# Input norms of the second attention and the second mixture made in the tail of the stage in front

## The chip, the cores and the metric

The kernel runs on the 8 cores of one Trainium2 chip. Every core works on its own 2 of 16 sequences (512 tokens of 128 channels), with no exchange between cores. The time is the device time of the slowest core in microseconds (us); of the kernel before it is 516.81 us, median of 3 runs (516.77 to 516.88). A core has five engines: TensorE (PE in the rows; PEld is its weight load), VectorE (DVE), ScalarE (ACT), GpSimd (POOL) and SyncE (SP, which only issues DMAs here). Each runs its own list of instructions in order, and they wait for one another by semaphores.

## What is computed

Four layers, each an attention and a feed-forward part, each followed by a residual sum and a layer norm. Only the neighbourhood of the change matters here:

```
x = layernorm(x + L0_attn(x))
x = layernorm(x + L0_ffn(x))      # first mixture, "f0": 8 experts, router is a small MLP
x = layernorm(x + L1_attn(x))     # second attention, "a1"
x = layernorm(x + L1_ffn(x))      # second mixture, "f1": 2 shared and 8 routed experts, sigmoid router
x = layernorm(x + L2_attn(x))     # selective scan, "m2"
...

L1_attn(x):  h = layernorm(x) * ln_scale + ln_bias;  c = h @ w_down;  q, k, v = c @ w_up ...
             out = softmax(q k / sqrt(64)) v @ w_out + x
L1_ffn(u):   experts see  u * rsqrt(mean(u*u) + 1.19e-7) * g   (g: one gain for shared, one for routed)
             experts = gelu(xn @ W1 + b1) @ W2 + b2
             scores = sigmoid(u @ centroids); the 2 best of 8, divided by the sum of all scores
             out = u + shared + gated routed
```

So the input of a1 is normalised twice (the layer norm after f0, then a1's own with scale and bias), and so is that of f1 (the layer norm after a1, then a root-mean-square norm). A layer norm's output has mean 0 and a variance v/(v+eps), where v is the variance of its input; the second norm's factor is a function of v too.

## The kernel before

**Layout.** X holds the 512 tokens as 4 tiles of 128 tokens x 128 channels. XH and XL hold the turned copy (channels x tokens) as a high part rounded to fp32r and the low rest; a product with them is three matmuls (`mm3`, L62 to L64: high x high, low weights x high, high weights x low). PSUM is eight banks of 128x512.

**Stages.** Each stage (a0, f0, a1, f1, m2, f2, a3, f3) is one program piece for all engines (`run`). The next piece begins on an engine when all engines have ended the one before; after f0 the semaphores are cleared as well and there is a barrier. Weights of the next stage are loaded and split ahead, in the piece in front (`ahead`). The order in each engine's list is written out by hand.

**A stage's end.** `Tail` (L65 to L118) ends one sequence: VectorE takes statistics of the output in PSUM (`dve_stats`, L284 to L293), GpSimd raises the variance to the power -1/2 (L109), VectorE normalises into X (L98), TensorE turns X into PSUM (L118), ScalarE rounds it into XH (L113), VectorE subtracts for XL (L104). The first mixture doesn't turn its output (`turned=False`).

**Start of the second attention.** Its statistics are taken from X again (L1637), then the power (L1357), normalisation (L1640), transposes (L1462), scale and bias by `tensor_scalar` (L1645), rounding (L1390), subtraction (L1649), and then the first matmuls, which make the latents (L1470). Meanwhile TensorE runs fillers: `keep_running` (L274) issues matmuls of zeros into a bank that nobody reads, 32 and then 11 here.

**Start of the second mixture.** The router's matmuls (L965) run from XH and XL. VectorE takes statistics of X (L1141 to L1144), GpSimd the power (L862), VectorE normalises (L1149), TensorE turns (L1016) between 20 and 5 fillers, ScalarE rounds with the gain (L900), VectorE subtracts (L1137, `rms_low`), for each of the two gains. ScalarE computes the sigmoid (L891) and VectorE chooses the experts: `choose_first`, `choose_second` (L1092 to L1095) and `set_gates` (L1098 to L1106), small chained instructions, all before the first hidden unit.

**Hidden units.** A mixture goes over units k (f1: 10 experts of 4, so 40). For each, TensorE makes the hidden bank (L950, L951, L954), ScalarE applies Gelu (L905), VectorE or every fourth time ScalarE rounds (L1165, L914), VectorE subtracts (L1174), and TensorE multiplies outward three units later (`outward`, LAG = 3, L62 to L64). Four hidden banks are in flight. Gates are turned by TensorE at unit GT (L973), kept by ScalarE (L917), their low part is made by VectorE (`low_gates`, L1110), and from unit 8 on the gate of each expert is spread over a bank (`gate`, L984).

## Time and profile before

| | |
|---|---|
| median of 3 runs | 516.81 us |
| the profiled execution: its own time | 516.67 us |
| its span (first to last instruction, core 7, the slowest) | 514.9 us |
| spans of the 8 cores | 507.9 to 514.9 us |
| busy: TensorE, VectorE, ScalarE, GpSimd | 86%, 77%, 47%, 41% of the span |

A row of the timeline gives start, busy time, engine, line, operation, what is written and read, how many instructions were merged, and in brackets the idle time of the engine before it and what ended it. Starts are in us from the span's start. Several merged instructions overlap in part: the time is that of the group. The granted clock is a fraction of 2.4 GHz, so 0.50 is 1.2 GHz.

### The profile page before, as it was taken

What the parts mean: (1) busy time and instruction counts of PE and PEld (TensorE: products, weight loads), DVE (VectorE), ACT (ScalarE), POOL (GpSimd) and SP (SyncE); (2) the same over time, 40 slices, a digit from 0 to 9 for tenths busy, and PEclk for the clock granted to TensorE, in tenths of its full rate; (3) what the DMA queues carried; (4) which work ended last, traced back from release to release, by engine and by line L of the source; (5) the groups of instructions that cost most, each with busy time, mean ns of one, the idle gap of its engine ahead of it and who ended that gap; (6) DMA issues with size and microseconds to landing.
All of it is one profiled execution on the core that took longest, in us unless ns stands there. A gap on an engine that the chain in (4) does not pass through costs nothing. (4 is left out here: it accounts for less than half of the span.)

```text
span 514.9 us, 6946 instructions; the slowest of 8 cores (507.9 to 514.9 us)
## 1 busy us (share of the span) xinstructions
PE 444.6 (86%) x2361; PEld 324.0 (63%) x2361; DVE 395.3 (77%) x782; ACT 240.9 (47%) x423; POOL 212.1 (41%) x198
## 2 busy tenths in 40 slices
PE   8979789788999999989999963988777999987892
PEld 6757556666888898867777721322255777765572
DVE  5897567567888865388888669999768688768794
ACT  2350945035344535277776257555315666432330
POOL 2782115225445441523554342777611465223131
PEclk9797989898999999999999965799997899997998
DMA  6820200220000000117220130000011130000000
GB/s 167 217 98 1 83 1 1 76 99 0 1 1 2 2 1 22 59 32 158 88 86 1 58 87 0 0 2 0 1 53 70 41 108 0 0 2 1 1 2 20
DMA packets 10876, 21.16 MB, mean 41 GB/s; under 512 B 3060, under 2 KB 5720, under 8 KB 10776
## 3 DMA queue, kind: packets, MB, share of 16 engines
q1 hardware_dynamic: 10376, 18.72, 11.8%
q0 software_dynamic: 320, 1.84, 1.6%
q8 instruction: 19, 0.31, 0.2%
q10 hardware_dynamic: 144, 0.15, 0.1%
q14 instruction: 17, 0.14, 0.1%
HBM read 20.44 MB, written 0.26 MB: 40 GB/s over the span
## 5 line engine op out<-in xcount | busy, mean ns | idle before, releaser
L1174 DVE TENSOR_TENSOR f_hl<-bank,f_hh 128x512 fp32r<-128x512 f32 x92 | 63.1, 688 | 7.8 <-PE bank L64 3.5
L857 POOL TENSOR_TENSOR f_w_l<-f_w_in,f_w_h 128x1024 fp32r<-128x1024 f32 (+1 forms) x19 | 41.1, 2163 | 52.6 <-ACT f_w_h L883 52.6
L274 PE MATMUL bank<-still 128*128 128x256 bf16 x421 | 55.7, 291 | 3.5 <-PEq L268 2.1
L1165 DVE CAST f_hh<-bank 128x512 fp32r<-128x512 f32 x66 | 45.5, 689 | 14.4 <-ACT bank L905 9.5
L274 PEld LDWEIGHTS bank<-still 128*128 128x128 bf16 x421 | 43.3, 104 | 12.4 <-issue 3.8
L1828 POOL TENSOR_TENSOR m_hc<-m_h,m_cs 128x512 f32<-128x512 f32 x32 | 40.6, 1270 | 25.0 <-DVE m_h L1986 25.0
L870 POOL TENSOR_TENSOR f_acc<-f_acc,f_tmp 128x512 f32<-128x512 f32 x20 | 25.8, 1289 | 55.6 <-DVE f_tmp L1125 55.4
L62 PE MATMUL bank<-f_hh,f_w_h 128*128 128x512 f32 x92 | 41.8, 454 | 5.7 <-DVE f_hl L1174 4.2
L1910 PE MATMUL bank<-m_hc,idF 128*128 128x512 f32 x64 | 38.5, 698 | 8.6 <-POOL m_hc L1828 8.5
L1368 POOL TENSOR_TENSOR a_up_in<-a_up_in 128x256 f32<-128x256 f32 x32 | 24.0, 761 | 49.4 <-DVE a_up_in L1663 49.2
L905 ACT ACTIVATE bank<-bank 128x512 f32<-128x512 f32 x52 | 30.0, 583 | 29.2 <-PE bank L954 29.0
L1986 DVE TENSOR_TENSOR_SCAN m_h<-bank,m_dbu 128x512 f32<-128x512 f32 x32 | 38.6, 1210 | 0.0
L64 PE MATMUL bank<-f_hl,f_w_h 128*128 128x512 f32 x92 | 36.9, 402 | 0.0
L63 PE MATMUL bank<-f_hh,f_w_l 128*128 128x512 f32 x92 | 36.8, 400 | 0.0
L905 ACT ACTIVATE bank<-bank,f_b 128x512 f32<-128x512 f32 x40 | 26.2, 659 | 15.0 <-PE bank L954 14.2
L1866 ACT ACTIVATE bank<-m_delta,m_a 128x510 f32<-128x510 f32 x32 | 22.1, 690 | 23.8 <-DVE m_h L1986 23.6
L1550 PE MATMUL bank<-a_va,a_pt 128*128 128x65 f32 x256 | 30.9, 275 | 0.0
L1550 PEld LDWEIGHTS bank<-a_va,a_pt 128*128 128x128 f32 x256 | 29.8, 192 | 0.9
L1400 ACT ACTIVATE a_pt<-bank 128x512 f32<-128x512 f32 x32 | 18.7, 595 | 24.1 <-PE bank L1535 24.1
L1910 PEld LDWEIGHTS bank<-m_hc,idF 128*128 128x128 f32 x64 | 10.7, 204 | 29.1 <-POOL m_hc L1828 26.0
L62 PEld LDWEIGHTS bank<-f_hh,f_w_h 128*128 128x128 f32 x92 | 17.7, 193 | 17.1 <-DVE f_hl L1174 7.3
L1674 DVE TENSOR_REDUCE a_negm<-bank 128x2 f32<-128x512 f32 x32 | 22.0, 688 | 6.0 <-PE bank L1509 5.5
(391 smaller groups left out, 1137.3 us busy)
## 6 DMA issues: line engine op xcount, KB each, us to landing
f_w_in<-in_f_w SPq DMA_DIRECT2D x19, 512.0 KB, 4.3
a_up_in<-in_a_up SPq DMA_DIRECT2D x5, 512.0 KB, 8.3
f_w_in<-in_f_w SPq DMA_DIRECT2D x8, 256.0 KB, 4.6
m_sel<-in_m_sel POOLq DMA_DIRECT2D x1, 1024.0 KB, 10.4
f_sel<-in_f_sel POOLq DMA_DIRECT2D x3, 256.0 KB, 7.6
a_fw_in<-in_f_w SPq DMA_DIRECT2D x1, 576.0 KB, 4.7
a_cs<-in_a_cs SPq DMA_DIRECT2D x2, 256.0 KB, 7.4
a_wout<-in_a_wout SPq DMA_DIRECT2D x1, 512.0 KB, 10.9
```

Of the source, the lines that this page charges most:

```text
L62: nc.tensor.matmul(out, wh, xh, start=start, stop=False)
L63: nc.tensor.matmul(out, wl, xh, start=False, stop=False)
L64: return nc.tensor.matmul(out, wh, xl, start=False, stop=stop)
L274: self.nc.tensor.matmul(bank[:, 0:T], self.still[:, 0:P], self.still[:], start=True, stop=True)
L857: pool.tensor_tensor(w_l[:, e % WR, :], w_in[:, e % RAW, :], w_h[:, e % WR, :].bitcast(F32), ALU.subtract).then_inc(w_low, 1)
L905: act.activation(hidden, hidden, act_fn, bias=b1[:, k:k + 1] if biases else 0.0).then_inc(h_act, 1)
L1165: v.tensor_copy(hh[:, k % HR, :], hidden).then_inc(h_high, 1)
L1174: v.tensor_tensor(hl[:, k % HR, :], hidden, hh[:, k % HR, :].bitcast(F32), ALU.subtract).then_inc(h_split, 1)
L1550: m = nc.tensor.matmul(out, pt[:, n % NP, k * T + t * P:k * T + (t + 1) * P], va[:, k, h, :], start=(k == 0), stop=(k == KC - 1))
L1828: pool.tensor_tensor(hc[:, q % RC, :], h[:, q % RH, :], cs[:, n % 2, :], ALU.mult).then_inc(hc_done, 1)
L1910: nc.tensor.matmul(ps[bY[k]][:], self.idF[:], hc[:, q % RC, :], start=(n == 0), stop=(n == NST - 1)).then_inc(sum_done, 1)
L1986: v.tensor_tensor_scan(h[:, q % RH, :], dA[q % RA], dbu[:, q % RD, :], 0.0, ALU.mult, ALU.add).then_inc(h_done, 1)
```

## The change

`Tail` gets `next_eps` and `next_x`. With them it also makes the next stage's normalised input: a second variance `v*(1+eps2) + eps2*eps` from the same statistics, one power over both, and two more normalisations per sequence from PSUM into `next_x`.

- f0 (`latent=True`): its tail makes a1's input, turned twice into two banks, scaled and rounded by ScalarE (Identity with scale and bias) from one, scaled and subtracted by VectorE from the other. a1 starts with its latent matmuls from XH and XL. The fillers of the tail go from 18 to 16 + 8, the 32 + 11 of a1's start are gone.
- a1: its tail makes f1's root-mean-square input, turned into bank 5 at the end; the fillers after it go from 8 to 5. f1 starts with the rounding from that bank; its statistics, power, normalisation, transposes and 20 + 5 fillers are gone, 8 fillers are put before the first outward unit.
- f1: `choose_second` moves behind unit 0, `set_gates` behind unit 1; the rounding and subtraction for the second gain move behind units 3 and 4 (the subtraction was behind unit 1); GT goes from 4 to 5.
- A one-column Sigmoid on ScalarE, whose result nobody reads, stands in a1 before its last wait but one.

```diff
     def dve_stats(self, dve, link):
...
+        ins = self.prog.norm_stats(link, y, self.st, self.mv, self.ve[:, 0:KC], KC, LN_EPS)
+        if self.next_eps is not None:
+            ins = self.nc.vector.tensor_scalar(self.ve[:, KC:], self.mv[:, :, 1], 1.0 + self.next_eps, self.next_eps * LN_EPS,
+                                               ALU.mult, ALU.add)
+        ins.then_inc(self.ve_done, 1)
...
+    def dve_next_norm(self, dve):
+        dve.wait_ge(self.rs_done, 1)
+        for t in range(KC):
+            m = self.nc.vector.tensor_scalar(self.next_x[:, t, :], self.out_ps[:, t * D:(t + 1) * D], self.mv[:, t, 0:1],
+                                             self.rs[:, KC + t:KC + t + 1], ALU.subtract, ALU.mult)
+        m.then_inc(self.next_done, 1)
...
@@ mixture
-        GT = 6 if router == "mlp" else 4
+        GT = {"mlp": 6, "sigmoid": 5, "logits": 4}[router]
...
-                if rms:
-                    pool.wait_ge(sse, 1)
-                    pool.tensor_tensor(rs[:], ve[:], self.mhalf[:, 0:NTILE], ALU.pow).then_inc(rrs, 1)
...
+                def rms_high(g):
+                    if g:
+                        act.wait_ge(rl_done, g)
+                    act.activation(RH[:, g, :], ps[bG][:], ACT.Copy, scale=gains[:, g:g + 1]).then_inc(rh_done, 1)
+                if rms:
+                    rms_high(0)
                 if router != "mlp":
                     score()
...
+                    if rms and k == 3:
+                        rms_high(1)
...
+                    if latent:
+                        act.wait_ge(tail[s].xt_ps, 1)
+                        act.activation(self.XH[:, s * T:(s + 1) * T], act_turn[s][:, 0:T], ACT.Identity, bias=self.latent_ln[:, 1:2],
+                                       scale=self.latent_ln[:, 0:1]).then_inc(tail[s].xh_kept, 1)
...
-                if rms:
-                    self.keep_running(ps[bO[1]], 20)
-                    pe.wait_ge(rn_done, 1)
-                    for t in range(NTILE):
-                        m = nc.tensor.transpose(ps[bG][:, t * P:(t + 1) * P], xn[:, t, :], self.idF[:])
-                    m.then_inc(rnt_ps, 1)
-                    self.keep_running(ps[bO[1]], 5)
...
+                    if rms and k == LAG:
+                        self.keep_running(ps[bO[1]], 8)
...
+                self.keep_running(ps[bH[0]], 16)
+                for s in range(S):
+                    if latent:
+                        pe.wait_ge(tail[s].next_done, 1)
+                        for bank in (act_turn[s], dve_turn[s]):
+                            for t in range(KC):
+                                m = nc.tensor.transpose(bank[:, t * P:(t + 1) * P], tail[s].next_x[:, t, :], self.idF[:])
+                        m.then_inc(tail[s].xt_ps, 1)
+                    else:
+                        tail[s].pe(pe)
+                self.keep_running(ps[bH[0]], 8)
...
-                    for t in range(NTILE):
-                        m = v.tensor_scalar(xn[:, t, :], self.X[:, t, :], rs[:, t:t + 1], None, ALU.mult)
...
-                if router != "mlp":
+                if router == "logits":
                     choose_second()
-                if rms:
-                    set_gates()
...
-                    if rms and k == 1:
+                    if rms and k == 4:
                         rms_low(1)
...
-                    if router == "mlp" and k == 1:
+                    if k == {"mlp": 1, "logits": -1, "sigmoid": 0}[router]:
                         choose_second()
-                    if k == {"mlp": 2, "logits": 0, "sigmoid": -1}[router]:
+                    if k == {"mlp": 2, "logits": 0, "sigmoid": 1}[router]:
                         set_gates()
...
+                def latent_in(s):
+                    dve.wait_ge(tail[s].xt_ps, 1)
+                    link(v.tensor_scalar(hf[s][:], dve_turn[s][:, 0:T], self.latent_ln[:, 0:1], self.latent_ln[:, 1:2],
+                                         ALU.mult, ALU.add))
+                    dve.wait_ge(tail[s].xh_kept, 1)
+                    v.tensor_tensor(self.XL[:, s * T:(s + 1) * T], hf[s][:], self.XH[:, s * T:(s + 1) * T].bitcast(F32),
+                                    ALU.subtract)
+                if latent:
+                    tail[0].dve_next_norm(dve)
+                    tail[0].dve_norm(dve)
+                    tail[1].dve_next_norm(dve)
+                    latent_in(0)
+                    tail[1].dve_norm(dve)
+                    latent_in(1)
+                    return
...
@@ latent_attention
                 ahead(act)
+                act.activation(self.act_pad[:], self.mhalf[:, 0:1], ACT.Sigmoid)
                 turned(LAST_TURNS[1])
                 tail[1].act(act)
...
-                self.keep_running(ps[bMISC], 32)
-                pe.wait_ge(xn_done, 1)
...
-                self.keep_running(ps[bMISC], 11)
...
                 tail[1].pe(pe)
-                self.keep_running(ps[bQK[0]], 8)
+                for s in range(S):
+                    pe.wait_ge(tail[s].next_done, 1)
+                    for t in range(KC):
+                        nc.tensor.transpose(ps[bRMS][:, (s * KC + t) * P:(s * KC + t + 1) * P], tail[s].next_x[:, t, :], self.idF[:])
+                self.keep_running(ps[bQK[0]], 5)
```

## Rows read from the trace of the kernel before

**Rows 1.** The page: granted TensorE clock in 40 equal slices, in tenths.
```profile
PEclk9797989898999999999999965799997899997998
```

**Rows 2.** Cores, of the slowest: span and mean granted clock.
```profile
core 7: 514.9 us, clock 0.931
```

**Rows 3.** Timeline, the first mixture's tail, core 7.
```profile
94.07 2.13 PE L274 MATMUL bank<-still 128*128 128x256 bf16 x18
...
94.44 0.71 POOL L109 TENSOR_TENSOR f_rstd<-f_var,mhalf 128x2 f32<-128x2 f32 x1 [2.31 <-DVE f_var L293]
...
96.07 0.73 DVE L98 TENSOR_SCALAR X<-bank,f_meanvar,f_rstd 128x128 f32<-128x128 f32 x2 [0.15 <-POOL f_rstd L109]
```

**Rows 4.** Timeline, the second attention's start.
```profile
98.33 5.32 PE L274 MATMUL bank<-still 128*128 128x256 bf16 x32 [2.13 <-PEq L268]
...
99.90 1.01 POOL L1357 TENSOR_TENSOR a_rs<-a_ve,mhalf 128x4 f32<-128x4 f32 x1 [3.86 <-DVE a_ve L293]
...
103.49 0.60 PE L1462 MATMUL bank<-idF,a_pt 128*128 128x128 f32 x4
...
104.13 0.99 DVE L1645 TENSOR_SCALAR a_pt<-bank,a_ln 128x256 f32<-128x256 f32 x2 [2.07 <-PE bank L1462]
...
105.15 0.88 DVE L1649 TENSOR_TENSOR a_hl<-a_pt,a_hh 128x256 fp32r<-128x256 f32 x2
...
105.63 0.39 PE L62 MATMUL bank<-a_hh,a_wdh 128*128 128x256 f32 x1 [0.34 <-DVE a_hl L1649]
```

**Rows 5.** Windows: stretch, busy us by engine, then granted clock, DMA share, GB/s.
```profile
98.00:100.00 2.00, 1.67 (x11) 1.30 (x12) 1.42 (x10) 0.00 (x0) 0.10 (x1) 0.71 0.11 9
100.00:102.00 2.00, 2.00 (x11) 1.44 (x10) 1.06 (x4) 0.00 (x0) 0.91 (x1) 0.50 0.87 288
102.00:104.00 2.00, 2.00 (x19) 1.78 (x18) 0.06 (x1) 0.00 (x0) 0.00 (x0) 0.94 1.02 399
```

**Rows 6.** Timeline, the first reader of the weights loaded in this stage.
```profile
121.48 0.51 ACT L145 ACTIVATE a_absw<-a_fw_in 128x384 f32<-128x384 f32 x1
```

**Rows 7.** Timeline, the second attention's tail.
```profile
209.48 0.60 ACT L1415 ACTIVATE a_up_in<-bank 128x512 f32<-128x512 f32 x1 [3.02 <-PE bank L1569]
...
212.45 0.72 POOL L109 TENSOR_TENSOR a_rstd<-a_var,mhalf 128x2 f32<-128x2 f32 x1 [1.47 <-DVE a_var L293]
213.21 0.73 DVE L98 TENSOR_SCALAR X<-bank,a_meanvar,a_rstd 128x128 f32<-128x128 f32 x2 [0.90 <-POOL a_rstd L109]
...
214.26 1.04 PE L274 MATMUL bank<-still 128*128 128x256 bf16 x8
```

**Rows 8.** Timeline, the second mixture's start.
```profile
215.57 1.28 ACT L891 ACT_TABLE_LOAD   x1 [0.72 <-PEq L245]
...
217.63 0.23 ACT L891 ACTIVATE f_te<-f_ta 128x32 f32<-128x32 f32 x1 [0.78 <-DVE f_ta L1075]
...
220.98 0.51 PE L950 MATMUL bank<-f_RH,f_w_h 128*128 128x512 f32 x1 [0.23 <-ACT f_RH L900]
...
221.71 0.18 DVE L1092 SCALAR_TENSOR_TENSOR f_ta<-f_s,f_te 128x32 f32<-128x32 f32 x1
...
222.53 1.28 ACT L905 ACT_TABLE_LOAD   x1
...
223.83 1.82 ACT L905 ACTIVATE bank<-bank,f_b 128x512 f32<-128x512 f32 x3
...
224.53 0.69 DVE L1165 CAST f_hh<-bank 128x512 fp32r<-128x512 f32 x1
...
226.00 0.50 PE L62 MATMUL bank<-f_hh,f_w_h 128*128 128x512 f32 x1 [1.59 <-DVE f_hl L1174]
...
231.20 0.68 DVE L1110 TENSOR_TENSOR f_gst<-bank,f_gst 32x512 fp32r<-32x512 f32 x1
...
233.61 0.50 PE L984 MATMUL bank<-f_gst,f_sel 64*128 64x512 f32 x1
```

**Rows 9.** Windows, a steady stretch of the second mixture.
```profile
240.00:260.00 20.00, 20.00 (x81) 14.55 (x80) 17.57 (x26) 15.25 (x24) 11.36 (x7) 1.00 0.35 115
```

More of the change, by code:

```diff
@@ L207, in build @@
             (a1_setup, a1_late_setup), a1 = self.latent_attention(a1_room)
-            f0_setup, f0 = self.mixture(f0_room, "mlp", ACT.Gelu, 0, 2, turned=False)
+            f0_setup, f0 = self.mixture(f0_room, "mlp", ACT.Gelu, 0, 2, latent=True)
             self.run(a0(self.load_x(a0_setup)), f0_setup, a1_setup, a1_late_setup)
@@ L696, in head_attention, with mixture @@
         return setup, main
-    def mixture(self, sb, router, act_fn, n_shared, ht, rms=False, biases=False, turned=True,
+    def mixture(self, sb, router, act_fn, n_shared, ht, rms=False, biases=False, latent=False,
                 high_by="scalar"):
@@ L933, in scalar @@
                 ahead(act, slice(1))
-                for s in range(S if turned else 0):
-                    tail[s].act(act)
+                for s in range(S):
[4 more added lines that the diff above has]
+                    else:
+                        tail[s].act(act)
             def tensor(pe, ahead):
@@ L1049, in tensor @@
                     turn_out(s, tmp[:, (NR - 1) % 2, :], True).then_inc(tail[s].y_ps, 1)
-                if turned:
-                    self.keep_running(ps[bH[0]], 16)
-                    for s in range(S):
+                self.keep_running(ps[bH[0]], 16)
[6 more added lines that the diff above has]
+                        m.then_inc(tail[s].xt_ps, 1)
+                    else:
                         tail[s].pe(pe)
-                self.keep_running(ps[bH[0]], 8 if turned else 18)
+                self.keep_running(ps[bH[0]], 8)
             def vector(dve, ahead):
@@ L1191, in vector @@
                     tail[s].dve_stats(dve, link)
+                def latent_in(s):
[5 more added lines that the diff above has]
+                                    ALU.subtract)
+                if latent:
+                    tail[0].dve_next_norm(dve)
[5 more added lines that the diff above has]
+                    return
                 for s in range(S):
                     tail[s].dve_norm(dve)
-                for s in range(S if turned else 0):
+                for s in range(S):
                     tail[s].dve_low(dve)
@@ L1387, in scalar @@
             def scalar(act, ahead):
-                for i in range(S):
-                    act.wait_ge(hf_done, i + 1)
-                    act.activation(hh[:, i * T:(i + 1) * T], hf[:, i * T:(i + 1) * T], ACT.Copy).then_inc(hh_done, 1)
                 for i in range(S):
@@ L1458, in tensor @@
                 issued = {"values": 0, "turns": 0}
-                self.keep_running(ps[bMISC], 32)
-                pe.wait_ge(xn_done, 1)
-                for t in range(NTILE):
-                    m = nc.tensor.transpose(ps[bPRE][:, t * P:(t + 1) * P], xn[:, t * P:(t + 1) * P], self.idF[:])
-                m.then_inc(xnt_ps, 1)
-                self.keep_running(ps[bMISC], 11)
                 for i in range(S):
-                    pe.wait_ge(hl_done, i + 1)
                     cols = slice(i * T, (i + 1) * T)
@@ L1736, in vector @@
                     if c == NORM0:
+                        tail[0].dve_next_norm(dve)
                         tail[0].dve_norm(dve)
@@ L1743, in vector @@
                 tail[1].dve_norm(dve)
+                tail[1].dve_next_norm(dve)
                 tail[1].dve_low(dve)
```

67 lines of the change are left out of this document (22 added, 45 removed).

## The prediction, made before the changed kernel was run

> **What bounds the kernel now.** I read the granted clocks of all cores first [rows 1, 2]: the time is that of core 7, span 514.9 us; its own execution took 516.67 us, so 1.8 us lie around the span, and it stands 0.14 us under the median of 516.81. The page's clock line shows TensorE at 2.4 GHz most of the time, with dips at stage boundaries. TensorE is busy 86% of the span; in the steady part of the second mixture it is busy 20.00 of 20 us [rows 9]. So work on VectorE, ScalarE or GpSimd in the middle of a stage is cheap, and what costs is where TensorE has nothing to do: the boundaries. I then read the timeline over the two boundaries that the diff touches. Every chain there is serial: statistics, power on GpSimd, normalise, transpose, round, subtract, first matmul. The reader is to see, in [rows 3, 4], that between the last statistics of the first mixture and the first real matmul of the second attention (L62, 105.63) TensorE runs only fillers (L274), and in [rows 7, 8] the same from 212.45 to 220.98, and then a stop of 1.59 us before the first outward matmul (226.00).
>
> **Boundary A, first mixture to second attention.** Removed from the attention's start: statistics of 4 tiles (98.33 on), the power of 128x4 (99.90, 1.01), 4 normalisations, the 4 transposes (103.49, 0.60), 2 scalings (104.13), 2 roundings, 2 subtractions (105.15), and 43 fillers. From TensorE's start (98.33) to its first real matmul (105.63) are 7.30 us [rows 4].
> Added in the mixture's tail, step by step from [rows 3]. One small instruction for the second variance per sequence: about 0.09 behind its like. The power becomes 128x4: 1.01 [rows 4] in place of 0.71. So GpSimd runs 94.53 to 95.54 and 95.60 to 96.61. VectorE is then one queue: four instructions for sequence 0 (0.36 apart, from the pair of 0.73 at 96.07), 95.58 to 97.03; two for sequence 1's new input to 97.75; scaling of sequence 0 (0.50, half of the 0.99 at 104.13) to 98.24; its subtraction (0.44, half of the 0.88 at 105.15) to 98.68; sequence 1's own norm (0.73) to 99.41; scaling and subtraction to 100.34. TensorE's fillers there, cut from 18 (2.13) to 16, end at 95.9; its 4 transposes (0.60) and ScalarE's rounding of sequence 0 (about as long as the subtraction, 0.44) lie under the two normalisations of sequence 1, those of sequence 1 under VectorE's queue from 97.75 to 99.41, so neither is on the path. VectorE ended at 96.80 before (96.07 + 0.73), so the tail grows by 3.54. Then the end of the program piece: 96.80 to 98.33 was 1.53 and stays. The first real matmul comes at 100.34 + 1.53 = 101.87 against 105.63: 3.76 gained.
> Price of the fillers. In [rows 5] TensorE was idle from 96.2 to 98.3; the clock then fell, 0.71, 0.50, 0.94 in three stretches of 2 us, or 3.4 us at 1.2 GHz, all of it under fillers, and was back for the real work. Those 32 fillers took 5.32 in place of 32 x 0.118 = 3.8 (0.118 is 2.13 / 18): such a fall costs a fully busy TensorE 1.5 us. After the change TensorE has only 8 transposes and 8 fillers between 96 and 101.9, and I expect the fall to meet the projections. They aren't all on the path (VectorE's products alternate with them), so between 0 and 1.5; I take 1.1, since the first 6 matmuls and the 4 of the first projection are wholly on it. If the fall comes twice, 3.0.
> The Trainium skill, "TensorE: Matmul & The Clock Gate" (Part 1), says that the throttled state is the default and activity releases it. The trace agrees with it: 0.50 at 100 to 102, 1.00 once the fillers had run. It speaks against removing fillers; by it alone the 1.1 could as well be the full 1.5, and the sum 512.6.
> The queues that move: SP's load of the fourth mixture's weights and the second mixture's loads begin 3.5 us later in absolute time, the reader (ScalarE's L145 at 121.48 [rows 6]) comes 2.7 earlier; the transfers fill 100 to 106 [rows 5], later 104 to 110, still 9 us ahead of 118.8. Nothing. A: 3.76 - 1.1 = **2.65 gained**.
>
> **Middle of the second attention.** Two more normalisations for sequence 0 (0.73) and a power longer by 0.3 stand among its last steps. Sequence 0's output is turned only at the last one, so I take nothing; at most 1.0, were VectorE the bound there.
>
> **Boundary B, second attention to second mixture.** The tail in front [rows 7]: variance +0.09, power 1.01 for 0.72, so normalise starts at 213.60 (was 213.21). TensorE's transposes of sequence 1 at 214.38, two of sequence 0 at once, two of sequence 1 once the new input is done (214.33 + 0.72 = 215.05), 5 fillers (0.13 each by the 8 in 1.04): end 216.0 against 215.30. Start of the next piece: 215.6 + 0.4 (if VectorE's end sets it) to + 0.7 (if TensorE's); I take 0.6, so 216.2.
> Then: ScalarE rounds from the ready bank at 216.2 (128x512, as the cast at 224.53: 0.7) to 216.9; VectorE subtracts (0.7) to 217.7; the router's 12 small matmuls (0.12 each, the fillers' pace) take 216.2 to 217.7; the first hidden unit runs 217.7 to 218.4. It began at 220.98 before: statistics, power, 4 normalisations and transposes are gone from this place. ScalarE: the sigmoid (0.23) at 218.0, its table (1.28 at 215.57) already loaded by the dummy in the attention's last wait (ScalarE idles 3.02 there, ahead of 209.48 [rows 7], and load and sigmoid are 1.5: nothing; without that cover 1.5). The Gelu table load follows at once, 218.2 to 219.5, because a load doesn't wait for what its function waits for: in [rows 8] the load of 215.57 runs two us ahead of its sigmoid at 217.63. The first Gelu starts at 219.5, not 223.83: 4.3 earlier, and VectorE's first cast at 220.2, not 224.53.
> "ScalarE: Activation LUTs" of the Trainium skill (What ACT_TABLE_LOAD costs) adds a drain of 1.38 to each switch. Here the load of 222.53 lasts 1.28 and the Gelu follows at 223.83, so the trace does not show it; with it the first Gelu would be at 220.9 and the sum 513.6.
> What is given back. Before, the choice of the second expert and the gates (221.71 to 224.53, 2.7 of work) lay under the table load; now they stand between the first hidden units on VectorE. Gates are needed for gate 0 at unit 8. VectorE finished the gates' low part at 231.20 + 0.68, 7.35 after its first cast. Now 2.7 of moved work and one more unit (GT is 5: 1.32) come before: 11.37 after 220.2 = 231.6, so gate 0 at 231.6 in place of 233.61. TensorE: the first split comes 1.4 after the first cast (226.00 against 224.53), so 221.65; two triples of matmuls, 0.70 each (226.00 to 233.61 holds ten and 4 transposes), to 223.05; then it waits for unit 1's split, which the second choice (half of the 2.7 and a little) moves to 224.5; eight triples and the transposes, 6.2, bring it to gate 0 at 230.7, where it waits 0.9 more. From there on it is the bound in both [rows 9], so its lead at gate 0 is what remains: **2.0 gained**, out of 4.3. Bounds: 0 if VectorE stays behind by more, 4.3 if the later units had slack to absorb it.
> The removal of 25 fillers against 8 new ones costs no clock, I take it: the page's clock line stays at 9 through the whole of slices 11 to 23, which hold this boundary [rows 1], and the new stops are of 1.5 at most.
>
> **Sum.** 2.65 + 2.0 = 4.65 gained. 516.67 - 4.65 = 512.0; with the 0.14 to the median, 512.2 us.
>
> **Rivals.**
> (1) TensorE's lead at gate 0 melts, VectorE stays the bound of the second mixture and B yields about 0: 516.8 - 2.65 = 514.2. For it: 2.7 of small serial instructions between units, and VectorE needs 0.68 eight times for four units, close to TensorE's pace. Against: 20.00 of 20 busy on TensorE.
> (2) No clock lost at A (a core on which the fall comes elsewhere sets the time), or VectorE catches up at B: 516.8 - 5.8 = 511.0, with both 508.7. For it: the product steps aren't bound by TensorE.
> (3) The other side: clock. Every fall of 3.4 us costs up to 1.5 under real work. The gross gain is 5.8; four falls more than before (two over the attention's thin start, two in the second mixture, whose start now has two stops) cancel it and five make 518.5. For it: the fall in the stretch from 98 [rows 5], after only 2 us of idleness. Against: fillers remain in both places, and the clock line shows no fall at B.
> (4) The change doesn't do what it says: the sigmoid's load stays at the second mixture's start. The rounding is then 1.28 later, the first Gelu about 1.0: 513.2.
>
> **Numbers.** Forecast 512.2 (own range 510.7 to 513.7) 0.52; rival 1 0.20; rival 2 0.14; rival 3 0.07; rival 4 0.07. Less than 0.2% (1 us) either way can't be told from no change. Range 509.3 to 515.3: it holds the forecast and rivals 1, 2 and 4 with about 1 us beyond rival 1, and leaves out rival 3 and both halves of rival 2 together. Faster 0.89 (all but rival 3 and a twentieth), same 0.05, slower 0.06.
>
> **What would show it.** Right: first L62-type matmul of the attention about 3.5 to 3.8 earlier than 105.63, with the clock at 0.5 over part of the first 4 us; one table load fewer between 215 and 224; first Gelu about 4 earlier relative to the tail's power; an idle of 1 to 1.5 on TensorE before outward unit 1 and one before gate 0. Wrong: a gap at the start of the attention larger than 1.6, a clock at 0.5 in the second mixture, or a gain at gate 0 that is no longer there at the mixture's end.

## The result, and the profile after

The changed kernel took 511.55 us (the median of 510.66 and 512.45) against 516.82 before: ratio 0.9898, 95% interval 0.9868 to 0.9928, so 5.3 us were gained where 4.65 had been forecast. Some executions are left out of every comparison here because the cores of one or both dies ran at a lower clock for long stretches (519.66 and 539.02 of the changed kernel), which leaves two each for the changed kernel and `b_only` and one for `pad_f1`.

The page of the changed kernel, its header and the clock line that answers to [rows 1]:

```profile
span 508.9 us, 6824 instructions; the slowest of 8 cores (504.2 to 508.9 us)
PEclk9797989988999999999999965799997999998996
```

The slowest core is now core 3, at 508.9; before it was core 7, at 514.9 [rows 2]. The profiled execution took 510.66, so 1.8 us lie around the span as before. Comparing the slowest core with the slowest core mixes the change with the luck of a core's clock, so the work below goes by intervals between marks that both kernels have. The marks: first statistics of the first mixture's tail; first latent matmul (L62); first rounding of a query half in the attention (ScalarE's a_QH); last statistics in the attention's tail; the second mixture's first router matmul; its first Gelu; its first cast; gate 0; its tail's first statistics; then the first statistics of m2's tail and of f2's tail, and the end of the last row that stores the output. Each interval is the difference of two starts in the timeline (the last one ends with that row).

| interval | before, core 7 | after, core 3 | after, all cores |
|---|---|---|---|
| statistics to latent matmul (A) | 12.25 | 8.19 | 8.18 to 8.20 |
| to first rounded query half | 4.88 | 5.59 | 5.42 to 5.88 |
| to the attention's last statistics | 100.81 | 101.22 | 100.04 to 101.22 |
| to the router's first matmul | 4.29 | 4.98 | 4.97, 4.98 |
| to the first Gelu | 8.22 | 3.28 | 3.28, once 3.68 |
| to the first cast | 0.70 | 0.76 | 0.76, 0.77 |
| to gate 0 | 9.08 | 13.41 | 13.23 to 13.58 |
| to the mixture's last part | 54.17 | 53.12 | 53.09 to 53.12 |
| the stage m2 | 88.27 | 88.39 | 87.54 to 88.41 |
| f2 | 74.78 | 73.22 | 71.75 to 73.90 |
| the rest | 60.86 | 60.66 | 60.06 to 60.66 |

Added up from the first mark on, core 3 is 5.49 us shorter than core 7 was (the other 0.5 of the 6.0 between the spans lies ahead of it), of which 3.85 lie in the first eight rows, the ones that the change touches, and 1.56 in f2, whose program is the same in both. Core 7 against core 7, the eight rows give 4.31. On the mean of the eight cores they give 3.69, and everything from the first mark on gives 3.98: the 5.3 of the slowest core is more than the change brought to a core on the mean.

Boundary A in the changed kernel, timeline of core 3 (start, busy us, engine, line, operation; in brackets the idle time before it), to be read against [rows 3, 4]:

```profile
93.99 2.00 POOL L124 TENSOR_TENSOR f_rstd<-f_var,mhalf 128x4 f32<-128x4 f32 x2 [2.38 <-DVE f_var L98]
...
95.04 0.73 DVE L113 TENSOR_SCALAR f_next_x<-bank,f_meanvar,f_rstd 128x128 f32<-128x128 f32 x2 [0.17 <-POOL f_rstd L124]
...
99.09 0.42 DVE L1210 TENSOR_TENSOR XL<-f_hf,XH 128x256 fp32r<-128x256 f32 x1
...
101.05 0.35 PE L62 MATMUL bank<-XH,a_wdh 128*128 128x256 f32 x1 [2.42 <-PEq L284]
...
106.64 0.42 ACT L1429 ACTIVATE a_QH<-a_up_in 128x256 fp32r<-128x256 f32 x1 [2.46 <-POOL a_up_in L1393]
```

VectorE is one queue from 95.04 to 99.51, the last subtraction ends it, and the first latent matmul follows 1.54 later: 1.53 had been carried over from before. TensorE stood idle for 2.42 ahead of it. The windows of the same core (stretch, busy us of PE, PEld, DVE, ACT, POOL, granted clock, DMA share, GB/s; compare [rows 5]):

```profile
98.00:100.00 2.00, 0.63 (x6) 0.32 (x4) 1.48 (x4) 0.36 (x1) 0.00 (x0) 1.00 0.00 0
100.00:102.00 2.00, 0.95 (x6) 0.98 (x7) 0.00 (x0) 0.00 (x0) 0.00 (x0) 0.89 0.00 0
102.00:104.00 2.00, 1.70 (x9) 1.41 (x8) 0.84 (x2) 1.02 (x2) 0.00 (x0) 0.50 0.48 64
104.00:106.00 2.00, 1.70 (x9) 1.50 (x10) 1.75 (x4) 0.17 (x1) 0.14 (x1) 0.76 0.97 370
...
212.00:214.00 2.00, 1.70 (x16) 1.42 (x14) 0.69 (x2) 0.69 (x1) 0.00 (x0) 1.00 0.15 25
214.00:216.00 2.00, 2.00 (x7) 1.64 (x8) 1.43 (x7) 1.41 (x2) 0.00 (x0) 0.54 0.96 354
216.00:218.00 2.00, 2.00 (x7) 1.60 (x6) 1.08 (x2) 1.43 (x3) 0.00 (x0) 0.60 0.36 145
...
240.00:260.00 20.00, 20.00 (x84) 15.32 (x84) 18.01 (x27) 14.96 (x24) 11.18 (x7) 1.00 0.34 114
```

The clock was 1.2 GHz from about 101.6 (0.89 over 100 to 102) through 104, now under real matmuls and no longer under fillers. It fell once more on this core from 214 to 218, where the forecast had seen no fall; that one lay where TensorE was ahead of the first Gelu. And in the steady stretch TensorE now begins 84 matmuls in 20 us where it began 81 [rows 9].

Boundary B, timeline of the same core, against [rows 7, 8]:

```profile
209.06 1.03 POOL L124 TENSOR_TENSOR a_rstd<-a_var,mhalf 128x4 f32<-128x4 f32 x1 [1.69 <-DVE a_var L98]
...
212.82 0.69 ACT L911 ACTIVATE f_RH<-bank,f_gains 128x512 fp32r<-128x512 f32 x1 [1.05 <-PEq L261]
...
214.58 0.23 ACT L906 ACTIVATE f_te<-f_ta 128x32 f32<-128x32 f32 x1 [1.07 <-DVE f_ta L1099]
...
214.82 1.28 ACT L921 ACT_TABLE_LOAD   x1
...
216.12 0.66 ACT L921 ACTIVATE bank<-bank,f_b 128x512 f32<-128x512 f32 x1
...
216.88 0.69 DVE L1177 CAST f_hh<-bank 128x512 fp32r<-128x512 f32 x1 [0.96 <-ACT bank L921]
...
221.54 0.18 DVE L1126 RECIPROCAL f_m<-f_m 128x4 f32<-128x4 f32 x1
221.58 2.37 POOL L875 TENSOR_TENSOR f_w_l<-f_w_in,f_w_h 128x1024 fp32r<-128x1024 f32 x1 [11.48 <-ACT f_w_h L898]
...
221.76 2.24 DVE L1127 TENSOR_TENSOR f_ta<-f_ta,f_m 128x32 f32<-128x32 f32 x1
...
224.03 0.27 DVE L1129 COPY f_G<-f_ta 128x32 f32<-128x32 f32 x2
...
224.35 0.63 PE L996 MATMUL bank<-idF,f_G 128*64 128x128 f32 x4 [1.45 <-DVE f_G L1129]
...
229.55 0.68 DVE L1134 TENSOR_TENSOR f_gst<-bank,f_gst 32x512 fp32r<-32x512 f32 x1
...
230.29 0.50 PE L1007 MATMUL bank<-f_gst,f_sel 64*128 64x512 f32 x1 [0.92 <-DVE f_gst L1134]
```

One table load is left here, and the first Gelu comes 3.28 after the stage's start in place of 8.22. Then stands a row that nobody had counted on: the multiplication of 32 gates per partition in L1127, whose like takes 0.19 elsewhere, lasts 2.24. It begins while GpSimd's L875 runs (221.58 to 223.95) and ends as that ends (224.00). Every core has one such row beside L875, and it isn't always the same instruction. Core 1:

```profile
220.94 2.38 POOL L875 TENSOR_TENSOR f_w_l<-f_w_in,f_w_h 128x1024 fp32r<-128x1024 f32 x1 [12.28 <-ACT f_w_h L898]
220.96 2.48 DVE L1129 COPY f_G<-f_ta 128x32 f32<-128x32 f32 x2
```

### The profile page after: what moved, and what is told of

Same layout as the page of the kernel before. It is cut to its first block and busy times, and to the rows that moved or that the text cites. A ratio compares the mean times of both kernels' runs of the same rounds, so it can differ in the third digit from the quotient of the medians.

```text
span 508.9 us, 6824 instructions; the slowest of 8 cores (504.2 to 508.9 us)
## 1 busy us (share of the span) xinstructions
PE 437.5 (86%) x2308; PEld 319.4 (63%) x2308; DVE 395.2 (78%) x764; ACT 241.6 (47%) x424; POOL 211.2 (41%) x196
## 5 line engine op out<-in xcount | busy, mean ns | idle before, releaser
L875 POOL TENSOR_TENSOR f_w_l<-f_w_in,f_w_h 128x1024 fp32r<-128x1024 f32 (+1 forms) x19 | 41.0, 2161 | 56.8 <-ACT f_w_h L898 56.8
L290 PE MATMUL bank<-still 128*128 128x256 bf16 x364 | 46.7, 284 | 1.4 <-POOL still L329 1.1
L62 PE MATMUL bank<-f_hh,f_w_h 128*128 128x512 f32 x92 | 41.2, 448 | 4.5 <-DVE f_hl L1186 3.0
L290 PEld LDWEIGHTS bank<-still 128*128 128x128 bf16 x364 | 36.5, 102 | 8.4 <-issue 1.7
L62 PEld LDWEIGHTS bank<-f_hh,f_w_h 128*128 128x128 f32 x92 | 17.6, 191 | 15.9 <-issue 7.3
```

The costliest lines, as they stand in the source:

```text
L62: nc.tensor.matmul(out, wh, xh, start=start, stop=False)
L290: self.nc.tensor.matmul(bank[:, 0:T], self.still[:, 0:P], self.still[:], start=True, stop=True)
L875: pool.tensor_tensor(w_l[:, e % WR, :], w_in[:, e % RAW, :], w_h[:, e % WR, :].bitcast(F32), ALU.subtract).then_inc(w_low, 1)
```

## The experiments

Ratios are to the kernel before, timed on the same chip; where a time is given alone it is that of a single run. Unless said otherwise a diff is against the changed kernel. The theory that the first runs were to test, read off the rows above: the two halves are independent, B's give-back is larger than forecast because one gate instruction is held while GpSimd runs, and the mixture gets part back behind gate 0 because its units run faster. The rivals: the moved instructions are too long by themselves; TensorE's lead is what comes back behind gate 0; clock falls, by core, make the differences.

**One half each.** `a_only` keeps the change at boundary A and has the old second mixture and attention tail; `b_only` the other way round (it also puts the attention's old `hh, hl` into XH and XL, for lack of 32 bytes of SBUF).

```diff
 # b_only, its first lines
-            f0_setup, f0 = self.mixture(f0_room, "mlp", ACT.Gelu, 0, 2, latent=True)
+            f0_setup, f0 = self.mixture(f0_room, "mlp", ACT.Gelu, 0, 2, turned=False)
...
```

> Only boundary A (first mixture's tail makes the second attention's input); the second attention's tail and the second mixture are as before. Theory 1 (the chain at A gives 4.1 us less 0.6 to 1.0 for the clock; B gives about 1): from the first mixture's last statistics to the attention's first latent matmul 8.2 us as in the changed kernel (12.25 before), from there to the first rounding of q 5.4 to 5.9 (4.88 before), the second mixture exactly as before (9.1 from its first cast to gate 0). Total 513.0 to 514.0, so 3 to 3.5 faster than before. Rival (most of the gain of 5.3 is the second mixture or chance in the clock): total above 515.

> Only boundary B (second attention's tail makes the second mixture's input, the dummy sigmoid, choice and gates moved between units); boundary A as before. Theory 1: 4.97 from the tail's statistics to the router's first matmul (4.29 before), first Gelu 3.3 later (8.2 before), 13.2 to 13.6 from the first cast to gate 0 (9.1 before), and so only 0 to 0.2 gained up to gate 0 and 1.1 at the end of the mixture: 515.5 to 516.2. Rival (B was worth the 2.0 of the prediction or more): 514.8 or less.

`a_only`: 0.9918 (0.9898 to 0.9938), 4.2 gained. Intervals: 8.18 to 8.20, 5.40 to 5.88, 99.75 to 100.96, then the old ones (4.30, 8.21 to 8.23, 0.70, 9.08 to 9.11, 54.16 to 54.21). `b_only`: 0.9951 (0.9932 to 0.997), 2.5 gained. Intervals: 12.23 to 12.27 and 4.86 to 4.88 as before, 101.06 to 101.20, 4.97, 3.28 (one core 3.48), 0.77, 13.21 to 13.41, 53.11 to 53.15. So in the intervals the halves are independent; the 0.3 in the attention's long interval come with B (two more normalisations for sequence 0 and a longer power stand there), and so does the faster end of the mixture. The totals don't add up in the same way: 4.2 and 2.5 are 6.7, and both halves together gave 5.3. The touched intervals gain 3.4 for A on five cores (4.0 on the other three), against the cores that had 12.25, and for B 0.8 on the mean of the cores and 0.5 on core 7. What the totals gain beyond that lies in stages that neither kernel changes.

**The gates one unit earlier.** `gates_k0`:

```diff
-                    if k == {"mlp": 2, "logits": 0, "sigmoid": 1}[router]:
+                    if k == {"mlp": 2, "logits": 0, "sigmoid": 0}[router]:
                         set_gates()
```

> The changed kernel with set_gates behind unit 0, right behind choose_second, instead of behind unit 1; nothing else. Theory 1 (one instruction of set_gates with both inputs in SBUF stands 2.05 to 2.24 us instead of 0.19 because GpSimd is at work on the low part of expert 2's weights, which begins with it): the gates are then set before GpSimd begins, every instruction of set_gates takes 0.19, gate 0 comes 11.2 to 11.6 after the first cast in place of 13.2 to 13.6, unit 1's split comes 1.2 later, and the mixture ends about 1.8 earlier; total 1.5 to 2 us under the changed kernel. Rival (the 2.2 us are something else, for example the wait for the scalar that reciprocal made, or are absorbed further on anyway): the long instruction stays, or gate 0 moves but the end of the mixture doesn't.

0.9836 (0.9804 to 0.9868), median 508.09. Cast to gate 0 is 11.54 to 11.56 on all eight cores, down from 13.2 to 13.6, and every other interval up to the mixture's end stays. The median is 3.5 below the changed kernel's, of which 1.7 to 2.0 are this chain; for the rest, f2 took 71.7 to 71.8 on six of the eight cores. Timeline of core 5, the slowest, VectorE and GpSimd:

```profile
219.63 0.18 DVE L1126 RECIPROCAL f_m<-f_m 128x4 f32<-128x4 f32 x1
219.84 0.19 DVE L1127 TENSOR_TENSOR f_ta<-f_ta,f_m 128x32 f32<-128x32 f32 x1
220.07 0.27 DVE L1129 COPY f_G<-f_ta 128x32 f32<-128x32 f32 x2
...
221.38 2.39 POOL L875 TENSOR_TENSOR f_w_l<-f_w_in,f_w_h 128x1024 fp32r<-128x1024 f32 x1 [12.24 <-ACT f_w_h L898]
...
222.17 0.68 DVE L1177 CAST f_hh<-bank 128x512 fp32r<-128x512 f32 x1
222.89 0.69 DVE L1186 TENSOR_TENSOR f_hl<-bank,f_hh 128x512 fp32r<-128x512 f32 x1
```

The same L1127 takes 0.19 when it is done before GpSimd starts, and the casts and subtractions that read PSUM keep their 0.68 and 0.69 beside GpSimd's instruction: it isn't VectorE as a whole that is held. On core 7 of the changed kernel it was L1122 (2.05), also an instruction with both inputs in SBUF. The Trainium skill, "SBUF — State Buffer" (Who interferes with whom), says that a VectorE instruction with two SBUF inputs contends with a GpSimd instruction that reads SBUF, for a port pair that is locked exclusively. By that rule up to 2.37 of waiting is to be expected, over with L875; the trace agrees, with 2.24 and 2.05 against 0.19. But on core 1 the row that was held is L1129, a copy whose one input and output are in SBUF: 2.48 for the pair in place of 0.27. So a hold doesn't need two inputs; what the rows have in common is that the VectorE instruction touches no PSUM.

**The old room in SBUF.** `pad_f1` allocates again, and never uses, the five tensors that the change removed from the second mixture; `skew192` only 192 bytes.

```diff
 # pad_f1
+                for name, shape in (("st", [P, NTILE, 6]), ("mv", [P, NTILE, 2]), ("ve", [P, NTILE]), ("rs", [P, NTILE]),
+                                    ("xn", [P, NTILE, D])):
+                    sb(name, shape)
 # skew192
+                sb("skew", [P, 48])
```

> The changed kernel with the five SBUF tensors of the second mixture that the change removed still reserved, unused: the same instructions, with RH, RL and what follows at their old distance. In the steady part of the second mixture a unit of six matmuls takes 1.36 us in the changed kernel and 1.40 before. Theory (place in SBUF): back to 1.40, and the mixture from gate 0 to its tail 54.2 instead of 53.1. Rival (the pace follows from which waits are near, or from the DMA traffic beside it): stays at 1.36 and 53.1.

> The changed kernel with 192 unused bytes per partition in front of RH and RL: they begin 192 bytes lower, which is the same remainder by 2048 as in the kernel before (160), and 352 in the changed one. Theory (the pace follows from the low part of the address, by which the operand's reads meet those of weights or other tensors): units of 1.40 and 54.2 from gate 0 to the tail, as with all five tensors reserved. Rival (distance to the other tensors or the size of the room): 1.36 and 53.1 stay.

`pad_f1`: 512.9. Gate 0 to the mixture's end is 54.15 to 54.20 again on all cores, as before the change, with cast to gate 0 still 13.19 to 13.41. `skew192`: 517.14, set by cores 2 and 3, whose mean granted clock was 0.891 and which took 61.1 over the interval; on the six others, with 0.933 to 0.936, it is 54.15 to 54.20. So the 1.06 that the mixture gets back after gate 0 is not TensorE's lead but the place of its data. In the built programs RH starts at byte 149664 in the kernel before, 151904 in the changed one and 151712 in `skew192`; modulo 2048 that is 160, 352 and 160. RL and the tail's small tensors move with it. The split weights, hh and hl don't move: modulo 512 they lie at 352 in all three programs, and RH and RL at 352 in the changed one alone. A steady unit is six matmuls. Before, core 7:

```profile
243.99 0.40 PE L62 MATMUL bank<-f_hh,f_w_h 128*128 128x512 f32 x1
...
245.39 0.40 PE L62 MATMUL bank<-f_hh,f_w_h 128*128 128x512 f32 x1
```

After, core 3:

```profile
245.22 0.39 PE L62 MATMUL bank<-f_hh,f_w_h 128*128 128x512 f32 x1
...
246.58 0.39 PE L62 MATMUL bank<-f_hh,f_w_h 128*128 128x512 f32 x1
```

1.40 against 1.36; `pad_f1` has 244.66 to 246.06, 1.40. Over the 32 units behind gate 0 that makes 1.1 to 1.3. That a shift of 192 bytes, of RH and of what is allocated behind it, brings the old pace back is shown; by what means an address does that isn't. It isn't only the readers of what moved: the time from the first outward matmul of a unit (L62, which reads hh) to the second fell from 237 to 227 ns too, as the mean of the steady units, though hh and the weights stay in place.

**The gates ahead of unit 0.** `gates_front` makes the second choice and the gates before the first cast, while the Gelu table is loaded, as the kernel before did.

```diff
-                if router == "logits":
+                if router != "mlp":
                     choose_second()
+                if router == "sigmoid":
+                    set_gates()
...
-                    if k == {"mlp": 1, "logits": -1, "sigmoid": 0}[router]:
+                    if k == {"mlp": 1, "logits": -1, "sigmoid": -1}[router]:
                         choose_second()
-                    if k == {"mlp": 2, "logits": 0, "sigmoid": 1}[router]:
+                    if k == {"mlp": 2, "logits": 0, "sigmoid": -1}[router]:
                         set_gates()
```

> The changed kernel with choose_second and set_gates in front of the first hidden unit, where they stood before. Theory 1 (on VectorE the choice and the gates cost 2.7 us wherever they stand, and between the units they also move the gates' low part behind five units): first cast 5.8 us after the router's first matmul (4.05 in the changed kernel), no instruction of 2 us, then 9.1 to gate 0, so 14.9 from the router's first matmul to gate 0, against 17.4 in the changed kernel and 15.6 with both behind unit 0. Total about 2.5 under the changed kernel, 0.7 under gates_k0. Rival (TensorE, idle for longer ahead of the first outward matmul, loses its clock in the full part): clock of 0.5 in the second mixture and 1 to 1.5 worse than gates_k0.

0.9884 (0.9848 to 0.9919), median 509.93. The first cast is 1.71 later (2.47 after the Gelu), gate 0 comes 8.97 to 9.02 after it: 11.45 in all against 12.32 in `gates_k0`, as short as the chain gets. But on cores 0 and 6 it took 10.55. Windows of core 0 and, below, of core 1 of `warm_k0`, the next experiment:

```profile
218.00:220.00 2.00, 0.12 (x2) 0.00 (x0) 1.86 (x8) 1.97 (x5) 0.00 (x0) 1.00 0.01 4
220.00:222.00 2.00, 1.87 (x7) 1.59 (x8) 1.97 (x5) 0.81 (x2) 1.18 (x1) 0.88 0.00 0
222.00:224.00 2.00, 2.00 (x6) 1.53 (x6) 1.93 (x4) 0.59 (x1) 1.72 (x2) 0.50 0.01 4
```

TensorE had next to nothing to do in 218 to 220, and from about 221.5 (0.88 over 220 to 222) the clock was at 1.2 GHz under real units: 1.57 lost on two cores. The total isn't better than `gates_k0`'s (the two intervals overlap), although the chain is 0.9 shorter: f2 took 73.2 to 74.8 on five of the eight cores here, against 71.7 on six of them there. So the rival of the clock is right in so far as one fall is as large as the gains at stake here.

**Fillers at A.** `warm_k0` is `gates_k0` with 15 fillers at the end of the first mixture in place of 8. `before_fill20` is the kernel before with 20 fillers for 32 at the start of the second attention.

```diff
 # warm_k0
-                self.keep_running(ps[bH[0]], 8)
+                self.keep_running(ps[bH[0]], 15 if latent else 8)
 # before_fill20, against the kernel before
-                self.keep_running(ps[bMISC], 32)
+                self.keep_running(ps[bMISC], 20)
```

> gates_k0 with 15 instead of 8 fillers at the very end of the first mixture, under VectorE's last instructions. Theory 1 (the time from the attention's first matmul to the first rounding of q, 5.4 to 5.9 instead of 4.88, is the clock at 1.2 GHz after TensorE's idle time over the boundary): the start of the attention isn't delayed (8.2), and either the clock holds (4.88) or falls on fewer cores or later. Rival (the idle time of the barrier alone is enough, 7 fillers don't help): 5.4 to 5.9 as before on all cores.

> The kernel before with 20 instead of 32 fillers at the second attention's start. In the kernel before, the cores whose clock fell under these fillers take 12.25 from the mixture's last statistics to the first latent matmul, the others 10.93: the slow fillers, not the norm's chain, held the transposes. Theory 1: with 20 fillers all cores take 10.9 to 11.4, so 1.3 of boundary A's 4.06 needed no change of the norm; the clock may stay low longer into the attention (5.4 or more to the first rounding of q in place of 4.88). Rival (the transposes waited for VectorE): 12.25 stays on the same cores.

`warm_k0`: 511.64. Latent matmul to rounded query half is 4.84 to 4.87 on all cores: the clock held over A, and that is the price it had in this interval, 0.55 to 1.0 (5.42 to 5.88 in the changed kernel). Not every core kept paying it: core 2 of the changed kernel, with 5.88, was 1.1 to 1.2 faster in the next interval (100.04 against 101.10 to 101.22), and its mean granted clock from the latent matmul to the attention's last statistics was 0.986 where the seven others had 0.968. Its fall at A stood in place of a later one, and by the end of the two intervals it had lost nothing against `warm_k0` (105.9 and 106.0). But cast to gate 0 is 12.96 to 12.99 on cores 1, 3, 5 and 7:

```profile
218.00:220.00 2.00, 1.65 (x6) 1.05 (x6) 1.69 (x11) 2.00 (x4) 0.00 (x0) 1.00 0.00 0
220.00:222.00 2.00, 0.00 (x0) 0.00 (x0) 1.90 (x7) 0.93 (x2) 1.55 (x1) 0.93 0.00 0
222.00:224.00 2.00, 1.99 (x5) 1.61 (x6) 1.97 (x4) 0.00 (x0) 1.37 (x2) 0.50 0.00 0
224.00:226.00 2.00, 2.00 (x10) 1.51 (x9) 1.97 (x4) 1.03 (x2) 0.00 (x0) 0.72 0.39 98
```

In `gates_k0` a fall came too, on core 0 at 214 to 218, while TensorE was ahead of the first Gelu, and cost nothing up to gate 0; core 0 of `warm_k0` has it at 212 to 216, as cheaply. On core 1 it came at 222, under units that count, and cores 1, 3, 5 and 7 each pay 1.4.

`before_fill20`: 513.13 in one run, 3.4 below the kernel before, whose nine runs beside it went from 513.93 to 517.03; so the intervals decide here and not the total. The first interval of A is 10.93 to 10.96 on every core; in the kernel before it was that on cores 0, 5 and 6 and 12.25 on the other five. Core 7 of the kernel with 20 fillers:

```profile
98.10 0.66 PE L1462 MATMUL bank<-idF,a_pt 128*128 128x128 f32 x4 [1.44 <-DVE a_pt L1640]
98.59 1.36 PE L274 MATMUL bank<-still 128*128 128x256 bf16 x11
100.30 0.38 PE L62 MATMUL bank<-a_hh,a_wdh 128*128 128x256 f32 x1 [0.35 <-DVE a_hl L1649]
```

The transposes wait for VectorE, where in [rows 4] they had waited for the last of 32 slow fillers. So 1.3 of A's 4.06 was no work that the change moved: it was fillers at half clock standing in front of the transposes.

**Without the dummy.** `no_dummy_k0` is `gates_k0` without the one-column sigmoid.

```diff
-                act.activation(self.act_pad[:], self.mhalf[:, 0:1], ACT.Sigmoid)
```

> gates_k0 without the dummy sigmoid. By the prediction the first Gelu comes 1.0 later. Theory 1, worked out anew from the changed kernel's rows (rounding ends 0.69 after the start, the logits are there 1.74 after it, a load takes 1.28): the sigmoid's load fits almost whole between the rounding and the logits, so the first Gelu comes 0.2 to 0.3 later, and so does gate 0. Rival: 1.3 later, because the load stands in front of the rounding.

507.8. The first Gelu comes 3.52 after the stage's start (3.69 on core 3), 0.24 later; gate 0 is again 11.54 to 11.57 behind the cast. Core 0:

```profile
213.81 1.28 ACT L906 ACT_TABLE_LOAD   x1
215.10 0.23 ACT L906 ACTIVATE f_te<-f_ta 128x32 f32<-128x32 f32 x1
```

The sigmoid's load fits almost whole into the 1.07 in which ScalarE waits for the logits anyway.

**Put together.** `best_k0` is `gates_k0`, `best_front` is `gates_front`, both with 15 fillers at the end of the first mixture, 26 (for 18) in the attention's tail and 12 (for 8) ahead of the first outward unit. `best_align` is `best_k0` with unused bytes that give the tensors of the third mixture, XH and XL among them, the low address part that the second has now.

```diff
-                self.keep_running(ps[bH[0]], 8)
+                self.keep_running(ps[bH[0]], 15 if latent else 8)
-                        self.keep_running(ps[bO[1]], 8)
+                        self.keep_running(ps[bO[1]], 12)
-                self.keep_running(ps[bQK[0]], 18)
+                self.keep_running(ps[bQK[0]], 26)
 # best_align besides
+            c.enter_context(nc.sbuf_tensor("skew", [P, 56], F32))
+            c.enter_context(nc.sbuf_tensor("skew_back", [P, 72], F32))
+            if router == "logits":
+                sb("skew", [P, 48])
```

> gates_k0 with fillers only where TensorE waits anyway: 15 for 8 at the end of the first mixture, 26 for 18 in the second attention's tail, 12 for 8 in front of the first outward unit. Theory 1 (clock): the start of the attention keeps 2.4 GHz on all cores (4.85 to the first rounding of q, as in warm_k0), the tail isn't longer (4.97), and the fall that half of warm_k0's cores show at the second mixture's start (12.97 instead of 11.55 from first cast to gate 0) is gone or rarer. Total 506 to 508, that is 0 to 2 under gates_k0. Rival (the falls only move): the same number of falls per core, total as gates_k0 within its interval or above.

> The same fillers with the choice and the gates in front of the first unit. Theory 1: 2.47 + 9.0 from first Gelu to gate 0 on all cores, 0.9 less than best_k0, if the clock holds; total 505.5 to 507.5. Rival (the clock): TensorE's longer wait ahead of the first split lets it fall on some cores, 10.55 to gate 0 there, and the total isn't below best_k0's.

> best_k0 with unused bytes in SBUF alone: 224 per partition ahead of X, XH and XL, 288 behind them, 192 ahead of the third mixture's hh and hl, so that XH, XL, hh and hl have there the remainder by 512 that its split weights have (352), as in the second mixture of the changed kernel. Theory (units of six matmuls take 1.40 where the moving operand's low address differs from the weights', 1.36 where it agrees): the third mixture's steady units go from 1.40 to 1.36, and its 35 units end about 1.2 us earlier. Rival (another property of the address): 1.40 stays.

`best_front`: 0.9828 (0.9804 to 0.9852), median 507.27, four runs within 0.8 us: the steadiest, and below the kernel before and the changed one. From `gates_k0` (0.9804 to 0.9868) it can't be told by the total. Its eight cores are within 1.3 us of each other (503.3 to 504.6), and all eight have 8.19, 4.85, 101.1, 4.97, 3.28, 2.48, 9.0, 53.1: no fall on either side of gate 0. `best_k0`: 0.9863 (0.9837 to 0.989), 508.93, with a fall before gate 0 left on cores 3 and 5 (12.95 to 13.0). `best_align`: 0.9891 (0.9866 to 0.9917), 510.77, a median 1.8 above that of `best_k0` (the intervals overlap) though its f2 took 70.94 to 71.01 on five cores against 71.7 at best. The pace is there, 1.36 for six matmuls in place of 1.39, but less came of it than the 1.2 expected, and on six cores the rest of the kernel became 2 us longer. Windows of core 0, `best_align`, in the last mixture:

```profile
490.00:492.00 2.00, 0.16 (x2) 0.00 (x0) 1.93 (x3) 0.00 (x0) 0.00 (x0) 1.00 0.00 0
492.00:494.00 2.00, 1.54 (x6) 1.14 (x6) 1.03 (x7) 0.15 (x1) 0.69 (x1) 0.54 0.00 0
494.00:496.00 2.00, 1.22 (x5) 1.23 (x6) 0.00 (x0) 0.72 (x2) 0.00 (x0) 0.50 0.00 0
```

and core 0 of `best_k0`, where the end is 2.0 shorter:

```profile
490.00:500.00 10.00, 5.96 (x48) 5.07 (x48) 7.84 (x15) 1.74 (x4) 2.73 (x2) 1.00 0.00 0
```

Why the clock falls there in one kernel and not in the other I can't say: the instructions are the same, only addresses and the moment differ. It isn't bound to the shift, since two cores of `a_only` and two of `warm_k0` had the same long end (39.9 from the last attention's first statistics, where the others have 37.2 to 38.2).

## Why the prediction came out as it did

The time (512.2 forecast, 511.55 measured) and the sign were right, but by terms that cancelled and by luck: A gave more than its 2.65, B less than its 2.0, and on core 3 against core 7 another 1.56 came from f2, which no term of the sum holds. 511.55 is as near to rival 2's 511.0 as to the forecast, though neither of rival 2's conditions came true, so the total doesn't choose between them. Step by step:

- **A, the chain.** 3.76 forecast; 4.06 on the five slower cores, 2.74 on the three others. Each row of the new tail was within 0.3 of its forecast. The sum started from the measured 105.63, so its size held; what the account had wrong is the cause of a third of it. On core 7 the old transposes waited for TensorE: 32 fillers at half clock held them for 1.3 (`before_fill20`). The rows for it stood in the prediction (5.32 in place of 3.8), read as harmless because only fillers ran.
- **A, the clock.** 1.1 forecast, 0.55 to 1.0 measured, and by `warm_k0` it is really the clock (on core 2 it came back in the next interval). The fall came at about 101.6 on core 3, under the latent and projection matmuls, as forecast.
- **Middle of the attention.** 0 forecast (at most 1.0), 0.3 lost (`b_only`).
- **B up to the first Gelu.** Tail +0.6 forecast, +0.68 measured; first Gelu 3.3 after the stage's start forecast, 3.28 measured. The load lasted 1.28 and the Gelu stands 0.02 behind its end (214.82, 216.12), so no drain shows, as taken. The Trainium skill, "ScalarE: Activation LUTs" (What ACT_TABLE_LOAD costs), would have put the Gelu 1.38 behind; the measured rows decide against it here.
- **B, cast to gate 0: this step failed.** 11.4 forecast, 13.23 to 13.58 measured. VectorE's moved 2.7 were priced by rows in which GpSimd was idle, while at their new place L875 of GpSimd runs. One instruction of 0.19 became one of 2.05 to 2.25, on core 1 a pair of copies of 0.27 one of 2.48. `gates_k0` takes the overlap away and measures 11.55. The lead at gate 0 was therefore not 2.0 but none: up to there B yields -0.68 + 4.94 - 0.07 - 4.15 = 0.04 on core 7.
- **Behind gate 0: this step failed too.** "TensorE is the bound, so its lead at gate 0 is what remains" took the pace of [rows 9] for a property of the stage. It went from 1.40 to 1.36 per unit because the removal of five tensors shifted addresses (`pad_f1`, `skew192`), and gave 1.06. So B's net 1.1 (0.8 with the 0.3 that it costs in the attention), where 2.0 had been forecast, is for a reason that the change doesn't intend; of its mechanism as forecast nothing was left at gate 0, which is what rival 1 said, by another cause than it gave.
- **The clock at B.** 0 forecast. A fall did come there, on cores 1 to 4 (0.54 and 0.60 over 214 to 218 on core 3; 0.58, 0.50, 0.50 and 0.72 over 212 to 220 on core 1). It cost little: core 1 lost 0.40 ahead of the first Gelu, and cast to gate 0 took 13.41 to 13.58 on these four, against 13.23 and 13.24 on the others, whose clock stayed at 1.00 from 212 to 220.
- **The dummy.** Rival 4 put it at 1.0; it is 0.24.
- **What is over.** The touched intervals give 3.9 (core 3 against core 7) or 4.3 (core 7 in both) and 3.69 on the mean of the cores, the kernel 5.3. The rest is in f2 and the stages after it: the slowest core before had 74.78 there, the slowest after 73.22, and single cores of either kernel 71.75 to 71.83. The steps of some 1.5 between cores go with the clock: before, f2 took 71.8 on the cores whose mean granted clock over it was 0.976, 73.3 where it was 0.953 and 74.8 where it was 0.932 (core 7 alone); after, 71.8, 73.0 to 73.3 and 73.8 to 73.9 at 0.976, 0.953 and 0.931. Whether the change has a part in it, through the moment at which a core reaches that stage, or the slowest core was merely luckier, these runs don't settle.
- **Rival 3** (clock turns the sign) didn't occur, though its mechanism did, in small: `gates_front` and `warm_k0` each lost to it on some cores about what the edit had gained.

## What to carry to other kernels

When small instructions are moved on VectorE, look at what GpSimd does at the new place: one that reads and writes SBUF alone can grow from 0.19 us to the rest of GpSimd's instruction, and shifting it by one unit took 1.7 to 2.0 us off the chain. Count fillers as work when they stand ahead of something: slow ones held real transposes for 1.3 us, too few let the clock fall under real matmuls. And check the steady pace before and after when a change frees or adds SBUF, since a pure change of address moved it by 3% here (1.40 to 1.36).

## What the runs showed of the hardware that was not expected

- A VectorE instruction that touches only SBUF can wait for the whole rest of a GpSimd instruction that reads SBUF: 0.19 us became 2.05 to 2.25 on seven cores, and on the eighth a copy with a single input was held (2.48 for a pair of 0.27). Beside the same GpSimd instruction, casts and subtractions that read PSUM kept 0.68 and 0.69 (`gates_k0`).
- Six 128x512 matmuls (fp32r) take 1.36 or 1.40 us by where RH and RL lie in SBUF: 352 or 160 bytes modulo 2048 for RH, with the split weights, hh and hl at 352 modulo 512 in both. With XH, XL, hh and hl of the third mixture moved to 352 modulo 512 as well, 1.39 became 1.36 there. Whether it is the agreement with the weights that counts or the place itself, no run here separates.
- The clock falls at different places on the eight cores of one execution, and a fall that is avoided at one place can reappear at the next thin one: with the clock held at A, four of eight cores paid 1.4 us ahead of gate 0 that none had paid, and a core that lost most at A was spared a later fall in the attention. With fillers at both places and the gates in front (`best_front`) no core of the profiled execution paid at either.
